# Deeper pipelining of the projection and light phases, block layouts for the scan's inputs, and a shorter round in the router

**Profiler page.** How to read it: one execution, slowest core, us unless ns; L and a number is a source line. 1 busy time by engine, 2 the same in 40 slices (tenths; PEclk the granted TensorE clock), 3 DMA queues, 4 the chain that set the end, 5 groups by cost and what they waited for, 6 DMA issues and landing times. The chain is left out here.

```text
span 7951.1 us, 159892 instructions
## 1 busy us (share of the span) xinstructions
PE 6810.9 (86%) x56168; PEld 3699.7 (47%) x56168; DVE 4658.0 (59%) x7366; ACT 3848.2 (48%) x6068; POOL 3024.5 (38%) x3050
## 2 busy tenths in 40 slices
PE   6777599999999999988619979899999999873599
PEld 3444255555555555545416645333333333341366
DVE  4656466666666666656551136677777777654411
ACT  3444355555555555545432134466666666544211
POOL 0000377777777777731113400022222222222243
PEclk9999899999999999989959999899999999986699
DMA  8666622422333223125401136533333333252111
GB/s 105 140 147 145 106 45 43 61 43 40 46 56 45 44 44 59 29 55 172 130 21 52 55 119 204 152 82 87 82 87 83 85 84 84 74 166 75 41 55 43
DMA packets 1263316, 653.13 MB, mean 82 GB/s; under 512 B 665302, under 2 KB 1244380, under 8 KB 1261404
## 3 DMA queue, kind: packets, MB, share of 16 engines
q1 hardware_dynamic: 1244508, 597.32, 33.7%
q0 software_dynamic: 18432, 50.36, 2.0%
HBM read 360.37 MB, written 285.54 MB: 81 GB/s over the span
## 5 line engine op out<-in xcount | busy, mean ns | idle before, releaser
L304 DVE TENSOR_TENSOR acc<-acc,state 128x1024 f32<-128x1024 f32 x1024 | 1262.4, 1233 | 500.8 <-PE acc L222 500.8
L319 ACT ACTIVATE state<-acc 128x1024 f32<-128x1024 f32 x1024 | 1048.0, 1023 | 1013.8 <-PE acc L250 1001.0
L1891 DVE TENSOR_REDUCE atmx<-atqp 128x2 f32<-128x1024 f32 x1024 | 1252.6, 1224 | 403.8 <-PE atqp L1810 350.4
L1945 ACT ACTIVATE atal<-atkp 128x512 f32<-128x512 f32 x2048 | 1114.2, 599 | 681.3 <-PE atkp L1819 679.9
L250 PE MATMUL acc<-dm,kr 64*128 64x256 f32 x8192 | 1128.8, 391 | 0.2 <-DVE dm L306 0.2
L193 POOL TENSOR_SCALAR kz<-kbuf,negq 128x512 f32<-128x512 f32 x256 | 653.9, 2554 | 643.2 <-PE acc L250 620.2
L250 PEld LDWEIGHTS acc<-dm,kr 64*128 64x128 f32 x8192 | 784.9, 187 | 69.7 <-issue 2.1
L199 POOL TENSOR_SCALAR kr<-krow,rowaq 128x512 f32<-128x512 f32 x512 | 790.2, 1573 | 0.0
L1789 POOL TENSOR_SCALAR_AFFINE_SELECT atlow<-atal 128x512 f32<-128x512 f32 x512 | 324.7, 634 | 1213.5 <-ACT atal L1945 1213.5
L1819 PE MATMUL atkp<-atqk 99*128 99x512 bf16 x2048 | 692.5, 387 | 53.5 <-DMA atqk<-atrow 3.6
L306 DVE TENSOR_TENSOR dm<-ret,colm 128x256 f32<-128x256 f32 x1024 | 435.4, 425 | 410.9 <-PE ret L232 410.9
(11 more groups left out here) (351 smaller groups left out, 9963.1 us busy)
## 6 DMA issues: line engine op xcount, KB each, us to landing
qk_dram<-prparts SPq DMA_DIRECT2D x384, 128.0 KB
atqk<-qk_dram SPq DMA_DIRECT2D x256, 192.0 KB, 2.9
atqk<-qk_dram SPq DMA_DIRECT2D x256, 128.0 KB, 2.8
v_rows_dram<-parts SPq DMA_DIRECT2D x32, 768.0 KB, 4.2
b_rows_dram<-parts SPq DMA_DIRECT2D x32, 768.0 KB, 6.7
rows<-v_rows_dram SPq DMA_DIRECT2D x64, 384.0 KB
rows<-b_rows_dram SPq DMA_DIRECT2D x128, 192.0 KB
xt<-in_L_attn_a_x_dram SPq DMA_DIRECT2D x32, 512.0 KB, 7.2
```

Source lines behind the costliest of these rows:

```text
L304: nc.vector.tensor_tensor(acc[:, u], acc[:, u], state[:, par, u], ALU.mult).then_inc(scaled_ready[u], 1)
L319: nc.scalar.activation(state[:, 1 - par, u], acc[:, u], ACT.Tanh).then_inc(state_ready[u], 1)
L1891: nc.vector.tensor_reduce(mx[:, e, 0, 2 * c:2 * c + 2], qp[:, c % 2], AX_X, ALU.max, negate=True).then_inc(mx_done, 1)
L1945: nc.scalar.activation(al[:, s, h], kp[:, w % 2], ACT.Exp).then_inc(ex_done, 1)
```

**Old kernel.**

| | us |
|---|---|
| median of 3 runs | 7955.49 (7951.45 to 7956.58) |
| the profiled execution's own time | 7952.85 |
| its span in the trace | 7951.1 |

**Reference program.**

```python
# recurrent layer, on layernorm(x)
xp = silu(einsum('btd,ed->bte', x, W_in))
k, v, q = proj(W_k), proj(W_v), proj(W_q)            # 8 heads of 32
beta = sigmoid(proj(W_beta) + b_beta)
def step(S, inp):
    k, v, q, beta = inp
    kn = k / (norm(k) + 1e-06)
    delta = v - einsum('bhij,bhj->bhi', S, kn)
    S = tanh(beta[..., None] * S + delta[..., None] * kn[..., None, :])
    Sq = einsum('bhij,bhj->bhi', S, q)
    return S, Sq * silu(Sq)
y = einsum('btm,dm->btd', cell_out, W_out)

# feed-forward layer, on layernorm(x)
light_out = gelu(rms_norm(x, light_gamma) @ w1 + b1) @ w2 + b2     # 256 -> 128 -> 256
s = einsum('bnd,d->bn', x, routing_token)
for _ in range(50):                                  # coor_descent
    a = log(k) - logsumexp(s + b)
    b = -relu(s + a)
sel_scores, sel_idx = top_k(exp(s + a + b), 256)
# heavy_out: the same feed-forward form, 256 -> 1024 -> 256, for the 256 selected tokens
return light_out + heavy_out
```

**Change tried.** In the projection each engine's program becomes a sequence of steps that hold parts of up to four tiles: TensorE runs the next tile's input projection between this tile's v and q projections and the transposes of the tile after it last, and v and beta are split one step later; xp gets two buffers. The column of zeros and the load of the last column of q are dropped; the scan's readout takes q of the step before from qz, so qz is released one step later. k and q go to DRAM in blocks of 128 tokens, v and beta with the token outermost; the scan loads v and beta in runs of 256 elements. In the light phases the statistics run a tile ahead of the scores, one power replaces two, and the scan's output is prepared two tiles ahead; light B scales the next tile before gelu. In the descent VectorE subtracts the shift in the same operation as the minimum, GpSimd has no part in it, and its loop is unrolled.

```diff
         rows_loaded = [sem(f"s_rows{e}") for e in (0, 1)]
         stored = [sem(f"s_stored{e}") for e in (0, 1)]
-        expanded, last_loaded, last_expanded, passed = map(sem, ("s_exp", "s_qlast", "s_qzl", "s_pass"))
+        expanded, passed = map(sem, ("s_exp", "s_pass"))
         AHEAD = 16
         EX = 16
-        CONSTS = 20
+        CONSTS = 21
         LOADS = 6 * 16
-        ROWLOADS, STORES = 3 * 16, 8 * 16
+        ROWLOADS, STORES = 5 * 16, 8 * 16
...
             def load_chunk(c, r):
-                now = bass.ds(c * TC, TC)
-                sp.dma_start(kbuf[:, r], kT[:, :, now]).then_inc(loaded[r], 16)
-                sp.dma_start(qbuf[:, r], qT[:, :, now]).then_inc(loaded[r], 16)
+                now, part, at = bass.ds(c * TC, TC), bass.ds(c // (P // TC), 1), bass.ds(c % (P // TC) * TC, TC)
+                sp.dma_start(kbuf[:, r], kT[part, :, :, at].rearrange("o p g t -> p (o g) t")).then_inc(loaded[r], 16)
+                sp.dma_start(qbuf[:, r], qT[part, :, :, at].rearrange("o p g t -> p (o g) t")).then_inc(loaded[r], 16)
                 for z in range(4):
                     sp.dma_start(krow[32 * z:32 * z + 32, r], kN[now].rearrange("t (u z) (r j) -> r t u z j", u=2, j=32)[:, :, :, z]
                                  ).then_inc(loaded[r], 16)
 
             def load_rows(m, e):
                 now = bass.ds(m * TS, TS)
-                sp.dma_start(rows[12:60, e, :, :, 0:256], vR[:, now].rearrange("r t u c -> r (t u) c")).then_inc(rows_loaded[e], 16)
+                sp.dma_start(rows[12:60, e, :, :, 0:256], vR[now].rearrange("t u z k c -> (z k) (t u) c")).then_inc(rows_loaded[e], 16)
                 for w in (0, 1):
-                    sp.dma_start(rows[64 * w:64 * w + 12, e].rearrange("k t u c -> k (t u c)"),
-                                 bR[w, :, now].rearrange("k t u c -> k (t u c)")).then_inc(rows_loaded[e], 16)
+                    for h in (0, 1):
+                        sp.dma_start(rows[64 * w:64 * w + 12, e, :, :, 256 * h:256 * h + 256].rearrange("k t u c -> k (t u) c"),
+                                     bR[now, :, 2 * w + h].rearrange("t u k c -> k (t u) c")).then_inc(rows_loaded[e], 16)
 
...
-            with nc.allow_non_contiguous_dma(reason="one column"):
-                sp.dma_start(qlast[:], qT[:, :, T:T + 1]).then_inc(last_loaded, 16)
...
+            nc.gpsimd.memset(qz[:, 1, TS - 1], 0.0).then_inc(consts_made, 1)
+            pool.wait_ge(consts_made, CONSTS)
             pool.wait_ge(masks_done, 3)
 
             def expand(m, r, k, e):
 
-                pool.wait_ge(outer_ready[1], m * TS + AHEAD - TS)
+                pool.wait_ge(outer_ready[1], m * TS + AHEAD - TS + 1)
...
-                    readout(1, t, par, lambda g: qz[:, e, k, g])
+                    readout(1, t, par, lambda g: qz[:, (s - 1) // TS % 2, (s - 1) % TS, g])
...
-                        readout(0, t + 1, 1 - par, lambda g: qz[:, e2, k2, g])
+                        readout(0, t + 1, 1 - par, lambda g: qz[:, e, k, g])
...
-        xp = sb("xp", [P, 2, 512])
+        xp = sb("xp", [P, 2, 2, 512])
...
-            sp.wait_ge(zero_ready, 1)
-            with nc.allow_non_contiguous_dma(reason="one column"):
-                sp.dma_start(qT[:, :, 0:1], zero[:]).then_inc(zero_stored, 16)
...
-                sp.dma_start(qT[:, bass.ds(B * 8, 8), bass.ds(tt * P + 1, P)], q_out[:]).then_inc(q_stored, 16)
...
-                sp.dma_start(kT[:, bass.ds(B * 8, 8), bass.ds(tt * P, P)], k_out[:]).then_inc(k_stored, 16)
...
+            def store_q(B, tt):
+                sp.wait_ge(q_put, B * 4 + tt + 1)
+                sp.sem_inc(passed, 1)
+                sp.dma_start(qT[tt, :, bass.ds(B * 8, 8)], q_out[:]).then_inc(q_stored, 16)
+
+            def store_parts(B, tt):
+                sp.wait_ge(part3, B * 4 + tt + 1)
+                sp.sem_inc(passed, 1)
                 part = parts[:].rearrange("p s (q x c) -> p (s q) x c", q=4, x=2)
-                sp.dma_start(vR[bass.ds(z * 12, 12), now, u].rearrange("k t o c -> t (k o) c"), part[:, :, 0]).then_inc(vb_stored, 16)
...
-                sp.dma_start(bR[bass.ds(z // 2, 1), :, now, u, bass.ds(z % 2 * 256, 256)].rearrange("w k t o c -> t (w k o) c"), part[:, :, 1]
-                             ).then_inc(vb_stored, 16)
...
+                for x, dst in enumerate((vR, bR)):
+                    at = dst[tt * P:tt * P + P, bass.ds(B // 4, 1), bass.ds(B % 4, 1)]
+                    sp.dma_start(at.rearrange("t u z k c -> t (u z k) c"), part[:, :, x]).then_inc(vb_stored, 16)
...
+            def step(m, b):
+                n, e = m * 4 + b, b % 2
+                reached = n + 2 if valid(m, b + 1) else TILES
+                if valid(m, b):
+                    project_k(n, e)
+                    project_vb(n, e, 0)
+                if valid(m, b + 1):
+                    project_in(n + 1)
+                if valid(m, b):
+                    project_q(n, e, reached)
+                    project_vb(n, e, 1)
+                    turn_k(n, reached)
+                if valid(m, b + 2):
+                    turn_x(n + 2)
+
+            steps(pe, step)
...
+            def step(m, b):
+                n, e = m * 4 + b, b % 2
+                if valid(m, b + 1):
+                    put_x(n + 1)
+                if valid(m, b - 1):
+                    put_k(n - 1)
+                if valid(m, b + 2):
+                    statistics(n + 2, e, m * 2 + (b + 2) // 2)
+                if valid(m, b - 1):
+                    first_rest(n - 1)
+                if valid(m, b):
+                    squares(n)
+                if valid(m, b + 2):
+                    inverse_deviation(n + 2)
+                if valid(m, b):
+                    normalise_k(n)
+                    put_b(n, 0)
+                if valid(m, b + 2):
+                    normalise(n + 2, e)
+                if valid(m, b + 1):
+                    silu(n + 1, 1 - e)
+                if valid(m, b - 1):
+                    last_part(n - 1)
+                if valid(m, b):
+                    put_b(n, 1)
+
+            steps(dve, step)
...
+            def step(m, b):
+                n = m * 4 + b
+                if valid(m, b - 1):
+                    beta(n - 1)
+                    first_part(n - 1)
+                if valid(m, b):
+                    square_k(n)
+                if valid(m, b + 2):
+                    deviation(n + 2)
+                if valid(m, b):
+                    norm_k(n)
+                    put_v(n, 0)
+                if valid(m, b + 1):
+                    sigmoid(n + 1)
+                if valid(m, b - 1):
+                    second_part(n - 1)
+                if valid(m, b):
+                    put_q(n)
+                    put_v(n, 1)
+
+            steps(act, step)
...
-                if valid(m, b):
-                    pool.wait_ge(ag_done, n * 4 + 4)
-                    wait(pool, scale_done, n * 2)
+                if valid(m, b + 1):
+                    pool.wait_ge(var_done, n * 2 + 4)
+                    wait(pool, scale_done, n * 2 + 2)
                     pool.sem_inc(passed, 1)
-                    nc.gpsimd.tensor_tensor(std[:], mv[:, :, 1], halves[:, 0], ALU.pow).then_inc(r2, 1)
-                    nc.gpsimd.tensor_scalar(veps[:], mv[:, :, 1], LN_EPS, None, ALU.add).then_inc(ve, 1)
-                    pool.wait_ge(ve, n + 1)
-                    pool.sem_inc(passed, 1)
-                    nc.gpsimd.tensor_tensor(rstd[:], veps[:], halves[:, 1], ALU.pow).then_inc(r1, 1)
+                    nc.gpsimd.tensor_tensor(roots[:], variance[:], halves[:], ALU.pow).then_inc(roots_done, 1)
...
                 n = m * 4 + b
-                if valid(m, b - 1):
-                    hidden(n - 1)
-                if first and valid(m, b + 1):
-                    turn_o(n + 1)
+                if valid(m, b):
+                    turn_x(n, b % 2, n + 2 if valid(m, b + 1) else NB)
                 if valid(m, b - 1):
                     light(n - 1)
-                if first and valid(m, b + 1):
-                    output_layer(n + 1)
+                if first and valid(m, b + 2):
+                    turn_o(n + 2)
                 if valid(m, b):
-                    turn_x(n, b % 2, n + 2 if valid(m, b + 1) else NB)
+                    hidden(n)
+                if first and valid(m, b + 2):
+                    output_layer(n + 2)
 
             steps(pe, step)
 
...
-            def normalise(n, e, f, uses):
+            def statistics(n, f, uses):
...
                     nc.vector.bn_aggr(mv[:, t], stats[:, t]).then_inc(ag_done, 1)
-                dve.wait_ge(r1, n + 1)
-                dve.wait_ge(r2, n + 1)
-                nc.vector.tensor_tensor(norm[:], std[:], rstd[:], ALU.mult).then_inc(r3, 1)
+                dve.wait_ge(ag_done, n * 4 + 4)
+                wait(dve, roots_done, n)
+                nc.vector.tensor_scalar(variance[:, 0], mv[:, :, 1], 0.0, None, ALU.max).then_inc(var_done, 1)
```

(177 more changed lines are left out.)

231 lines of the change are left out of this document (93 added, 138 removed).

**After the run.** The edit saved 3.7% of the run time.

| | before | after |
|---|---|---|
| median, us | 7954.09 (4 runs, 7951.45 to 7956.58) | 7656.16 (4 runs, 7654.58 to 7662.13) |
| ratio | | 0.9627 (0.961 to 0.9644) |
| span in the trace, us | 7951.1 | 7660.4 |

The kernel became 298 us faster, 3.7%. The phases run one behind the other, so the two traces give each phase's part. The table takes the first load of each phase as its start (the descent's end is its last minimum).

The account below looks back on a forecast made before the run. Summed phase by phase, with TensorE taken to bound the projection and GpSimd's expansion keeping slack in the scan: 318 us saved, less 8 for filling and draining, predicted 7645 us, range 7585 to 7735.

Parts of the forecast that it names:

- Projection: Projection phase: covering TensorE's waits takes a tile from 26 us to 20.7, minus 165 us; the dropped zeros add minus 25.
- filling and draining: All changed phases: 8 us taken off the summed gain for longer filling and draining.
- Column of zeros: Start of the projection: without the one-column store, most of VectorE's 32.73 us wait for the first x goes, minus 25 us.
- Light A: First light phase: a tile falls from 11.97 to 10.6 us, TensorE's matmuls taking 10.3, minus 43 us.
- Light B: Second light phase: statistics a tile ahead and one power take a tile from about 9 us to 6.6, minus 75 us.
- Descent: Both routers, 98 rounds: GpSimd's shift ends only 0.1 us after VectorE's minimum, so minus 10 us.
- Scan: Scan phase: later release of qz takes 5.1 us of GpSimd's 10.74 idle, smaller runs are fetched ahead; no cost.
- The strongest way to a slower kernel: Scan: expansion's slack is used up, 64 groups grow by 5.1 us each, giving 326 us back, 7971 us; slower 0.02.

**Why the total was right and three of its terms were not.**

The main cause of the outcome, 7954 to 7656 us, is the new order of work, in the light phases most of all. With both light phases put back to their old form the kernel took 7814 us, so they carry 150 of the 298 us; with only their order put back, and the one power kept, it took 7785 us and the two phases were 125 us longer. With the projection put back to its old order, on the new layouts, its end moved from 783.2 to 861.9 us: 79 us (the whole kernel lost 56 of them, as the phases behind ran somewhat shorter in that kernel). The dropped column of zeros is worth 26 us and the shorter round of the two descents 29. The prediction of 7645 us was 11 us off, but it was reached with one term 85 us too large and two that were 57 us too small together. That they cancelled was luck.

- **Projection, forecast 190 us less, measured 105: this step failed.** The prediction listed TensorE's waits for what VectorE hands it (xp, the input projection after silu, and xnT, the normalised x transposed) and for v, and took it that an order which covers them leaves nearly TensorE's own pace, 20.7 us a tile. The first two did vanish (76.0 and 51.3 us became 1.5 and 1.3). But v and beta are now split into their bfloat16 parts one step later, so the parts of a tile are stored only shortly before ScalarE wants to write the next ones into the same buffer: from the second store's issue to that write 17.7 us passed in a tile of the kernel before and 6.5 in one of the kernel after, which is the time that the store takes to land (6.5 us). ScalarE waited 152.9 us for it. VectorE, which takes its work in order too, waited behind ScalarE (146.5 us). So the v in PSUM was freed late, and TensorE's wait for that rose from 38.2 to 73.9 us, with its clock granted at 0.94. A second buffer for the parts, nothing else, removed all of it: the kernel took 7536 us, TensorE was busy 450.00 of 450 us at a granted clock of 1.00, and a tile took 18.7 us instead of 22.3. The prediction had looked at which buffers the waits named, and not at which single buffer the move of work would make tight. It also listed 38.7 us of waiting for xn beside the others; that is one wait at the start of the phase, behind the first x, and nothing that a new order of the tiles can cover, but the sum went by tiles and did not use it.
- **The same term, its filling and draining.** In 31 steps of the pipeline, from the first to the last transposes of x, 793.7 us became 691.1, 102.6 less; but from the last transposes to the scan's first load 43.1 became 68.6, 25.5 more. With the second buffer for the parts it was 54.5: 14 of the 25.5 us are the same wait for the store, and 11 are left, put down to the part of the last tiles that is then still to do. The prediction gave 8 us to that in all phases.
- **Column of zeros, forecast 25, measured 26: right.** The kernel before stored 32 KB of zeros as 8192 single elements, 34.8 us from issue to landing, with the first x queued behind it. With the column gone, the new layouts in place and the order of before, the wait for x fell from 32.73 to 3.3 us, and 26.2 us were left of that at the end of the phase. The Trainium skill, DMA: Bandwidth & Descriptors, Rules for kernel authors, says that a last dimension that isn't contiguous becomes one descriptor for each element; the trace agrees: in its first 60 us the kernel before moved 9392 packets of under 512 bytes and the kernel after 1264, and the 34.8 us for 32 KB stand beside 4.2 and 6.7 us for the two 768 KB stores of the parts in the same kernel.
- **Light A, forecast 43, measured 81: this step failed in size, and named a wait that did not set the pace.** The prediction gave a tile 10.3 us of TensorE's groups and 2.72 us of VectorE standing behind two powers on GpSimd, and expected 10.6 for the tile. With one power in place of the two, in the old order, VectorE's wait for the roots fell from 86.8 to 60.0 us and the phase only from 420.4 to 415.7. What went with the new order is TensorE's two waits for ScalarE's evictions, 36.1 and 36.8 us for the phase. After the change TensorE is busy 259.00 us of a stretch of 259, and a tile takes 9.4 us (291.9 us for 31, from the first tile's statistics to the last's), less than the 10.3 that the sum took for a floor. The groups' times in the timeline overlap: a group of 3.62 us is followed by the next one's start after 3.45. Before, with its gaps, the same engine was busy 275.28 us in 341, 9.8 a tile, already less than 10.3.
- **Light B, forecast 75, measured 68: right in size, with a part that the sum did not have.** A tile went from 9.2 to 6.9 us, the sum had 6.6. VectorE's wait for the roots fell from 86.9 to 14.8 us. But TensorE's busy time fell too, from 221.6 to 188.2 us for the same matmuls, while its granted clock over the phase rose from 0.81 to 0.87; the prediction had no term for the clock. Of the two changes, the single power matters most where it is waited for: in the old order it gave 26 us over both phases, in the new one, where the statistics run a tile ahead, putting the two powers back cost 8 us at the same granted clocks.
- **Descent, forecast 10, measured 29: this step failed in size.** The prediction counted only the 0.1 us by which GpSimd's shift ended behind VectorE's minimum. A round fell from 2.09 to 1.79 us; with the loop put back, and the shift left on VectorE, it took 1.90. So 0.11 us are the loop's, and 0.09 are exp's (720 to 628 ns, as its bias became a constant), which leaves 0.10 for GpSimd's absence, the one part that the prediction had; it is what is left over, as no run took the shift back to GpSimd alone. The Trainium skill, ScalarE: Activation LUTs, What ACT_TABLE_LOAD costs, gives about 93 ns for each operand that is a column instead of a constant; the 92 ns here agree.
- **Scan, forecast unchanged: right.** It took 2636.6 us before and 2629.6 after, and 2622.6 to 2636.8 in six other traces with the same new scan code, so the 7 us are no effect that can be told. The later release of qz, the spread q that the readout now takes from the step before, was paid out of GpSimd's slack: it waited 643.2 us before and 638.9 after. The strongest way to a slower kernel, that this slack is used up, did not come about. The smaller runs of the rows showed only in the DMA share of the scan's middle, 0.32 to 0.35.

**What to carry to other kernels.**

When work of a tile is put off by a step to fill another engine's gaps, list every single-buffered tile that it touches, and set the time from its store's issue to landing against the time until the next write: here 12 KB more a partition for a second buffer were worth 126 us, more than the 79 us that the reordering of that phase had brought. A deeper pipeline has its price at the end of the phase, here 11 us (and 14 more through the same buffer), which a sum by tiles leaves out. Before a term is booked to the wait of one engine, see which engine sets the pace: in light A a third of VectorE's wait for GpSimd went away and the phase lost 1%. And in a chain of small operations count what each operand and each loop costs, not only which engine ends last.

**What the runs showed of the hardware that was not expected.**

- A gap of TensorE costs more than itself. In the kernel after, 2.09 us of waiting for v were followed by eight matmuls of 5.40 us, where the same eight take 3.60 at other places; the mean of these matmuls was 674 ns and the granted clock 0.94. Without the gaps the mean was 592 ns and the clock 1.00, 38 us less in 512 matmuls. Of its two levels, 2.4 and 1.2 GHz, the lower is what brings the mean of the stretch below 1: while the 5.40 us ran, from 410.1 us on, the granted clock was 0.50 between 411.5 and 413.0 us, and it was 1.00 again from 415.3. It came after some gaps and not after each: the next tile's 2.24 us of waiting were followed by 3.70, at 1.00.
- GpSimd's power took 1.01 us for 128x4 and 1.64 to 1.91 for 128x8. So one power of eight columns costs nearly as much as two of four; with the preparation moved to VectorE, the wait for the roots fell by 0.84 us a tile in the old order (86.8 to 60.0 us in 32 tiles).
- A round in a loop on ScalarE and VectorE, each waiting for the other, was 0.11 us longer than unrolled, the gap between two dependent operations of VectorE being 0.35 us from start to start instead of 0.24.
